# Attention max pass with the heads of a pair in two partition halves and 64-row matmuls

**Profiler page.** How to read it: one execution, slowest core, us unless ns; L and a number is a source line. 1 busy time by engine, 2 the same in 40 slices (tenths; PEclk the granted TensorE clock), 3 DMA queues, 4 the chain that set the end, 5 groups by cost and what they waited for, 6 DMA issues and landing times.

```text
span 2893.6 us, 41186 instructions; the slowest of 8 cores (2877.1 to 2893.6 us)
## 1 busy us (share of the span) xinstructions
PE 2705.6 (94%) x13328; PEld 1213.4 (42%) x13328; DVE 1112.5 (38%) x1734; ACT 1087.3 (38%) x1923; POOL 332.0 (11%) x307
## 2 busy tenths in 40 slices
PE   5899999998888799999999999999999999999798
PEld 2343344333333344444444444444444444444343
DVE  5888888887888635111010010110100100101345
ACT  1778777887777740211201202102112012021025
POOL 1000000110000211120120110111101101101001
PEclk8999999999999999999999999999999999999999
DMA  8441112333221655882784675577378279189558
GB/s 131 59 74 38 48 45 52 70 65 65 59 48 45 118 117 94 138 118 50 128 121 66 113 115 93 90 116 115 68 114 139 44 117 160 24 137 145 132 143 294
DMA packets 153542, 282.73 MB, mean 98 GB/s; under 512 B 15232, under 2 KB 80896, under 8 KB 153344
## 3 DMA queue, kind: packets, MB, share of 16 engines
q0 software_dynamic: 126432, 212.86, 46.9%
q1 hardware_dynamic: 24608, 58.85, 6.2%
q10 hardware_dynamic: 2304, 8.39, 0.8%
HBM read 356.52 MB, written 75.50 MB: 149 GB/s over the span
## 4 chain that ended last, share of the span: by engine, by line
PE 80%; DVE 6%; ACT 4%; issue 4%; DMA 4%; POOL 0%; DVEq 0%; SPq 0%; ACTq 0%; POOLq 0%
PE ps L639 30%; PE ps L614 29%; PE ps L554 5%; PE ps L527 5%; PE ps L498 5%; DVE mx L872 3%; ACT E L1149 3%; PE ps L359 2%; DMA xTs<-xT 1%; PE ps L410 1%; PE ps L411 1%; DMA y<-ffna 1%; PE ps L567 1%; DVE zt L697 1%; DMA out<-y 1%
## 5 line engine op out<-in xcount | busy, mean ns | idle before, releaser
L639 PE MATMUL ps<-w2h,hT 128*128 128x512 bf16 x4096 | 897.9, 379 | 32.2 <-ACT hT L1163 17.3
L614 PE MATMUL ps<-xinT,w1p 128*128 128x512 bf16 x4096 | 891.7, 379 | 4.7 <-DVE xinT L919 2.4
L1163 ACT ACTIVATE hT<-ps 128x512 bf16<-128x512 f32 x512 | 305.1, 597 | 1485.9 <-PE ps L614 1469.8
L1149 ACT ACTIVATE E<-ps 128x512 bf16<-128x512 f32 x1024 | 594.0, 594 | 147.4 <-PE ps L554 105.3
L872 DVE TENSOR_REDUCE mx<-ps 128x1 f32<-128x1024 f32 x512 | 618.1, 1222 | 62.4 <-PE ps L527 49.7
L639 PEld LDWEIGHTS ps<-w2h,hT 128*128 128x128 bf16 x4096 | 396.8, 98 | 504.7 <-issue 41.0
L614 PEld LDWEIGHTS ps<-xinT,w1p 128*128 128x128 bf16 x4096 | 399.0, 98 | 484.4 <-issue 8.2
L1042 DVE TENSOR_SCALAR y<-ps,g 128x512 f32<-128x512 f32 x120 | 90.0, 750 | 1040.2 <-PE ps L639 1035.3
L527 PE MATMUL ps<-latZ,qs 128*128 128x512 bf16 x1024 | 386.2, 381 | 38.0 <-DVE mx L872 17.7
L554 PE MATMUL ps<-qs,latS 128*128 128x512 bf16 x1024 | 388.5, 379 | 25.0 <-ACT E L1149 22.3
L498 PE MATMUL ps<-E,lv 128*128 128x512 bf16 x1024 | 388.4, 379 | 10.2 <-ACT E L1149 4.4
(11 more groups left out here) (196 smaller groups left out, 1038.4 us busy)
## 6 DMA issues: line engine op xcount, KB each, us to landing
w2h<-w POOLq DMA_DIRECT2D x15, 4096.0 KB, 40.0
w1p<-w POOLq DMA_DIRECT2D x29, 2048.0 KB, 16.8
xt<-x SPq DMA_DIRECT2D x32, 512.0 KB, 3.8
ffna<-zt SPq DMA_DIRECT2D x30, 512.0 KB, 5.0
l<-ffna SPq DMA_DIRECT2D x24, 512.0 KB, 10.0
xTs<-xT POOLq DMA_DIRECT2D x16, 512.0 KB, 19.9
out<-l ACTq DMA_DIRECT2D x16, 512.0 KB, 11.1
xg<-zt POOLq DMA_DIRECT2D x30, 256.0 KB, 3.2
```

What stands on the lines that cost most here:

```text
L614: mm = t.matmul(ps[n % 3], w1_sb[j // 8][:, k, (j % 8) * 128:(j % 8 + 1) * 128], xinT_sb[:, k, :], start=(k == 0), stop=(k == 7))
L639: mm = t.matmul(ps[3 + n % 2], hT_sb[:, fc, sp * 128:(sp + 1) * 128], w2_sb[dc][:, fc, :], start=(fc == 0), stop=(fc == 31))
L1149: c.activation(out=E_sb[:, n % 8, :], in_=ps[n % 2], func=AF.Exp, scale=1.0 / 16.0).then_inc(s_exp, 1)
L1163: c.activation(out=hT_sb[:, j, :], in_=ps[n % 3], func=AF.Gelu).then_inc(s_ge, 1)
```

**Timings so far.**

- median of 3 runs: 2889.4 us (2887.86 to 2889.6)
- the profiled execution's own time: 2895.26 us
- its span on the slowest core: 2893.6 us
- PE, DVE, ACT busy over the span: 2705.6, 1112.5, 1087.3 us
- PE, DVE, ACT busy from 300 to 600 us: 280.48, 245.63, 236.37 us
- PE, DVE, ACT busy from 600 to 900 us: 260.20, 249.51, 222.72 us

**Computes.**

```
# 16 sequences of 2048 tokens, width 1024, 8 heads of 256, key/value latent of 64
q = (x @ Wq.T).reshape(b, t, 8, 256)
kv_latent = x @ Wkv_down.T                      # 64 wide
k = (kv_latent @ Wk_up.T).reshape(b, t, 8, 256)
v = (kv_latent @ Wv_up.T).reshape(b, t, 8, 256)
scores = einsum('bqhd,bkhd->bhqk', q, k) / 16
attn = softmax(scores)                          # needs the maximum of each row
x = layernorm(x + einsum('bhqk,bkhd->bqhd', attn, v) @ Wo.T)
# then a feed-forward layer of 8 experts (top 512 tokens each), residual, layernorm
```

**Patch.** The queries of even heads stay in partitions 0 to 63 and those of odd heads go to partitions 64 to 127; a second latent tile `latR` holds the latent in its upper half and the row of ones in row 0. A slot of the max pass now holds 512 columns of two heads: two matmuls of 64 rows, one in each half of the partitions, stand next to each other in TensorE's program, each writing a PSUM bank of its own, at every second place of the step. The numbers of max matmuls (1024) and of slots (512) stay the same. VectorE reduces a slot to two maxima for each partition. Both heads of a pair get their maxima at the end of the second of two steps; the two transpositions, one copy and eight small DMAs follow in every second step, in the step just ahead of the pair's first.

```diff
-    latZ = [at(f"latZ{b}", [128, T], BF16, (R4, R5 + 8 * KB)[b] + 4 * KB) for b in range(NB)]
+    latR = [at(f"latR{b}", [128, T], BF16, (R4, R5 + 8 * KB)[b] + 4 * KB) for b in range(NB)]
...
-                    t.wait_ge(s_tc, min(g + 2, NR))
+                    t.wait_ge(s_tc, min(g // 2 + 1, NR // 2))
...
-                        j, kh, hb = kp // 4, kp // 2 % 2, kp % 2
-                        k0 = kh * 1024 + hb * 512
+                        ra, j, kc = r2 // 2 * 2, r2 % 2 * 2 + kp // 8, kp // 2 % 4
                         n = SLOT[("max", s, kp // 2)]
-                        if hb == 0:
+                        if kp % 2 == 0:
                             free_slot(n)
-                        mm = t.matmul(pw[n % 2][:, hb * 512:(hb + 1) * 512], q_sb[:, r2 % 8, j * 128:(j + 1) * 128],
-                                      latZ[batch(r2)][:, k0:k0 + 512], start=True, stop=True)
-                        if hb == 1:
-                            mm.then_inc(s_p1, 1)
+                            t.matmul(pw[n % 2][:, 0:512], q_sb[0:64, ra % 8, j * 128:(j + 1) * 128],
+                                     latS[batch(r2)][0:64, kc * 512:(kc + 1) * 512], start=True, stop=True)
+                            t.matmul(pw[n % 2][:, 512:1024], q_sb[64:128, (ra + 1) % 8, j * 128:(j + 1) * 128],
+                                     latR[batch(r2)][64:128, kc * 512:(kc + 1) * 512], start=True,
+                                     stop=True).then_inc(s_p1, 1)
...
-                        if s >= -2 and s + 2 < NR:
-                            t.wait_ge(s_neg, s + 3)
-                            t.transpose(psb[6 + (s + 1) % 2][:, 0:128], neg_sb[:, s % 2, :],
-                                        id_sb[:, :]).then_inc(s_tt, 1)
+                        if s % 2 == 1 and -1 <= s < NR - 1:
+                            t.wait_ge(s_neg, (s + 1) // 2 + 1)
+                            for h in range(2):
+                                mm = t.transpose(psb[6 + (s + 1) % 2][:, h * 128:(h + 1) * 128], neg_sb[:, h, :],
+                                                 id_sb[:, :])
+                            mm.then_inc(s_tt, 1)
...
-                        t.matmul(ps[n % 2], latS[batch(s)][:, kp * 128:(kp + 1) * 128], q_sb[:, s % 8, :], start=True,
+                        lat = latS[batch(s)] if s % 2 == 0 else latR[batch(s)]
+                        t.matmul(ps[n % 2], lat[:, kp * 128:(kp + 1) * 128], q_sb[:, s % 8, :], start=True,
                                  stop=True).then_inc(s_s, 1)
...
-                    v.tensor_copy(q_sb[0:64, (2 * i + 1) % 8, :], bank[64:128, 0:512]).then_inc(s_p1v, 1)
+                    v.tensor_copy(q_sb[64:128, (2 * i + 1) % 8, :], bank[64:128, 0:512]).then_inc(s_p1v, 1)
...
-                        v.reduce_max(mx_sb[:, r2 % 2, j // 2, j % 2:j % 2 + 1], pw[n % 2],
-                                     axis=AX.X).then_inc(s_p1v, 1)
+                        v.reduce_max(mx_sb[:, r2 // 2 % 2, :, r2 % 2 * 2 + j // 4, j % 4],
+                                     pw[n % 2].rearrange("p (h k) -> p h k", h=2), axis=AX.X).then_inc(s_p1v, 1)
...
-                if s + 2 < NR:
-                    y.wait_ge(s_tc, s + 3)
-                    for j in range(4):
-                        y.dma_start(out=q_sb[64:65, (s + 2) % 8, j * 128:(j + 1) * 128],
-                                    in_=tT_sb[j:j + 1, s % 2, :]).then_inc(s_mr[s % 2], 16)
+                if s % 2 == 1 and -1 <= s < NR - 1:
+                    y.wait_ge(s_tc, (s + 1) // 2 + 1)
+                    for h in range(2):
+                        row = 64 if h == 0 else 0
+                        for j in range(4):
+                            y.dma_start(out=q_sb[row:row + 1, (s + 1 + h) % 8, j * 128:(j + 1) * 128],
+                                        in_=tT_sb[j:j + 1, h, :]).then_inc(s_mr[h], 16)
```

More of the change, by code:

```diff
@@ L278, in build @@
     sm_sb = keep("sm", [128, 2, 16], F32, 128)
-    mx_sb = keep("mx", [128, 2, 4, 2], F32, 64)
+    mx_sb = keep("mx", [128, 2, 2, 4, 4], F32, 256)
     neg_sb = keep("neg", [128, 2, 128], BF16, 512)
@@ L538, in tensor_prog @@
                             gate_product(side[:, 256:264], first_job(s)[1]).then_inc(s_z, 1)
-                        if s == -2:
+                        if s == -1:
                             t.wait_ge(s_pjv, 5)
                             t.wait_ge(s_cst, 3 * 16)
-                        if s >= -2 and s + 2 < NR:
-                            t.wait_ge(s_neg, s + 3)
-                            t.transpose(psb[6 + (s + 1) % 2][:, 0:128], neg_sb[:, s % 2, :],
-                                        id_sb[:, :]).then_inc(s_tt, 1)
+                        if s % 2 == 1 and -1 <= s < NR - 1:
[4 more added lines that the diff above has]
+                            mm.then_inc(s_tt, 1)
                         if s == DIG0 + NRAD + 3:
@@ L660, in vector_prog @@
                 v.memset(latS[b][64:65, :], 1.0).then_inc(s_init, 1)
-                v.memset(latZ[b][64:128, :], 0.0).then_inc(s_init, 1)
+                own(v.memset(latR[b][0:64, :], 0.0))
+                v.memset(latR[b][0:1, :], 1.0).then_inc(s_init, 1)
                 v.memset(lv_sb[b][:, :, 0:64], 1.0).then_inc(s_init, 1)
@@ L677, in vector_prog @@
             v.wait_ge(s_pja, 5)
-            v.tensor_copy(latZ[0][0:64, :], latS[0][0:64, :]).then_inc(s_lz, 1)
+            v.tensor_copy(latR[0][64:128, :], latS[0][0:64, :]).then_inc(s_lz, 1)
             v.wait_ge(s_pj, 7)
-            v.tensor_copy(q_sb[0:64, 1, :], ps[4][64:128, :]).then_inc(s_pjv, 1)
+            v.tensor_copy(q_sb[64:128, 1, :], ps[4][64:128, :]).then_inc(s_pjv, 1)
             for i in range(2, 4):
@@ L877, in vector_prog @@
                         side = 6 + (s + 1) % 2
[L878 to L882, removed]
+                        if s % 2 == 1 and -1 <= s < NR - 1:
+                            m = (s + 1) // 2
+                            v.wait_ge(s_tt, m + 1)
+                            for h in range(2):
+                                v.wait_ge(s_mr[h], m * 64)
+                            v.tensor_copy(tT_sb[0:4, :, :].rearrange("p h q -> p (h q)"),
+                                          psb[side][0:4, 0:256]).then_inc(s_tc, 1)
                         if first_job(s) is not None and first_job(s)[0] == "z":
@@ L890, in vector_prog @@
                             places(0, ps[side])
-                if r2 < NR:
+                if r2 < NR and r2 % 2 == 1:
                     v.wait_ge(s_p1v, DVE_AT[SLOT[("max", s, 7)]])
-                    v.reduce_max(neg_sb[:, r2 % 2, 0:4], mx_sb[:, r2 % 2, :, :], axis=AX.X,
+                    v.reduce_max(neg_sb[:, :, 0:4], mx_sb[:, r2 // 2 % 2, :, :, :], axis=AX.X,
                                  negate=True).then_inc(s_neg, 1)
@@ L898, in vector_prog @@
                     v.wait_ge(s_p1a, ACT_AT[SLOT[("x", 21, 2)]])
-                    v.tensor_copy(latZ[1][0:64, :], latS[1][0:64, :]).then_inc(s_lz, 1)
+                    v.tensor_copy(latR[1][64:128, :], latS[1][0:64, :]).then_inc(s_lz, 1)
                 if s == DIG0 - 2:
@@ L1219, in gpsimd_prog @@
             load_wq(3)
-            g.memset(q_sb[64:128, :, :], 0.0).then_inc(s_qz, 1)
+            for r in range(8):
+                z = g.memset(q_sb[64:128, r, :] if r % 2 == 0 else q_sb[0:64, r, :], 0.0)
+            z.then_inc(s_qz, 1)
             g.dma_start(out=wv_sb[:, :, :], in_=wvp_d[:, :, :]).then_inc(s_wv, 16)
```

**Estimate beforehand.** The prediction took TensorE to set the pace in the attention stage, with VectorE close behind. It summed 2889 + 60 (changes of rows) + 20 (late copies) - 20 (hidden in existing waits) to about 2950 us, between 2850 and 3015.

**Outcome.** Slower: a run takes 2.2% more time than it did.

The kernel after takes 2953.6 us against 2889.5 us: the ratio is 1.0221 with a 95% interval of 1.0201 to 1.0241, so it is slower by 64 us. (Some executions, of either kernel, fall into a state with a lower clock on one die; they are left out of every time and ratio here, and with the one such run of after its median is 2953.9 us.) All of the loss lies ahead of the feed-forward stage: its first matmul starts at 1095.1 us in the trace of after and at 1028.2 us in that of before.

The account below looks back on a forecast made before the run.

Parts of the forecast that it names:

- the changes between 128 and 64 rows: Attention-stage slots: matmul overlap lost at both changes, 2 x 0.17 us; net 0.12 us more a slot, about 60 us.
- 20 us for the copies: Attention stage, first head of each pair: last row copy lands 0.7 us late in 32 pairs, about 20 us.
- 20 us hidden: Attention stage: some 20 us of the 80 us added hide in waits that exist already.
- What running side by side saved: Max matmuls of a slot: if both array halves truly work at once, 0.21 us less a slot.

**Why the time was right and its sum was not.**

The change made the kernel 2.2% slower, 2953.6 us against 2889.5 us, and the main cause is the late row copies, the small DMAs that bring the negated maxima into the query tile: TensorE waits 75 us for them, and runs at half its clock behind the longer waits. With the copies sent to a tile that nothing reads, no score matmul waiting for them, and all else kept, 64-row pairs included, the kernel took 2867.9 us. The 64-row matmuls themselves changed next to nothing: with the same pairs over all 128 rows it took 2948.1 and 2949.3 us, and without the wait 2868.9 us against 2867.9 us.

The prediction said 2950 us, from 60 us for the changes between 128 and 64 rows, 20 us for the copies, and 20 us hidden. The total was right by luck: neither term of 60 us and of 20 us was, and their errors cancelled. Of the 20 us that were to hide in waits that existed already, the traces show 8: TensorE's waits for VectorE and ScalarE up to 1100 us went from 106 to 98 us.

- **The changes of rows: the step that failed.** The prediction took the whole overlap of successive matmuls, 0.17 us, as lost at both changes, 0.34 us against the 0.21 us that two matmuls side by side save, so 0.12 us of loss a slot (0.13 by these rounded figures). Measured in the timeline, the change into 64 rows costs 0.10 us and the one out of them 0.11 us. That is what the pair saves: value matmul and pair take 0.63 us, where three matmuls took 0.64 us. The term is near zero, not 60 us: between pairs of 64 and of 128 rows lay 5 us with the wait and 1 us without it. That the changes cost this by themselves was seen in the kernel before with each max matmul cut to 64 rows and no partner: 0.86 us for three matmuls where 0.65 stood, and 3005 us in all. The Trainium skill, TensorEngine Tiling, Key Properties, says that different tiles can execute matmuls in parallel and that changing the tiling mode drains TensorE; the traces agree with the first, with equal starts of a pair, and show 0.10 us lost at each change. That this loss is a drain is not shown, and it is not the whole overlap of 0.17 us that the prediction took a drain to cost.

- **What running side by side saved, the changes of rows took back.** Each pair stood between matmuls of 128 rows, so each 0.21 us won was followed by 0.21 us paid.

- **The copies: right in mechanism, four times too small.** The prediction saw that the maxima of a pair's first head now come half a step ahead of their use and not a step and a half, and put 0.7 us of lateness on each of 32 pairs, 20 us in all. The trace of after has 75 us, mostly waits of several microseconds, up to 5.3. The timeline shows one: transposed at 523.80, copied to SBUF at 524.91, issued from 525.25, in use at 533.35, 4.50 us late. What failed is the landing time: the sizing took the median over the stage of before, 1.7 us. In the very kernel step whose timeline it read, the four copies took 4.1 to 6.0 us to land, median 5.1, and the fourth, issued at 509.8, landed near 515.8, some 5 us after the 510.72 at which it would be needed. Nobody waited for it there. Beside those copies two pieces of the weights `w1`, 256 KB each, had been issued, and after the change it is pairs with such company that wait: the 12 pairs from 489 to 875 us waited 51.6 us with a median landing of 4.2 us, and the 8 pairs from 250 to 470 us, without `w1` but with the same eight copies a pair, 5.5 us with a median of 1.7 us. From 528.5 to 533.3 us the DMA engines were 92% busy at 177 GB/s. That the other transfers made the copies late is read from these stretches; a run with `w1` moved away was not tried.

- **What the prediction left out: the clock behind a long wait.** After each of two waits of 5.3 and 4.5 us, TensorE ran for about 4.8 us at a granted clock of 0.51 and 0.50, its lower level of 1.2 GHz. Twelve matmuls took what some 22 take at 2.4 GHz, about 2.2 us lost each time. Behind all 12 waits from 489 to 875 us, of 2.3 to 5.3 us, the clock was 0.50 to 0.53 for at least 2.4 us; behind five waits of 0.5 to 1.2 us it stayed at 1.00. From 600 to 900 us the granted clock was 0.92; without the wait it was 0.99. How the 86 us that came back without the wait divide between the wait and the clock was not separated, nor is it a plain sum: TensorE's waits for VectorE and ScalarE came to 98 us with the wait and to 106 us without it.

- **What stays open.** Without the wait the kernel is 0.9% faster than before (0.9913, 0.9893 to 0.9933), with 64-row pairs or without them. All of it lies ahead of the feed-forward stage, whose first matmul starts at 1004.2 us (1003.5 us over 128 rows) and at 1028.2 us before. So something in the rest of the change, the order of the max matmuls or the half as many copies and final reductions on VectorE, is worth some 25 us; the loss of 64 us is what the wait and its clock cost, some 86 us, less this gain. Which of them it is was not tried, nor a schedule that keeps the maxima and gives the copies a step more.

**What to carry to other kernels.**

When a change batches small results, follow the first consumer of the batch: the producer now ends later for it, and slack of a step and a half can become half a step without any engine doing more work. Size such a chain by the landings in the step where it will run and beside the transfers that share it (4.2 us here, and 1.7 us where no weights were loaded), not by the median over a stage in which nobody waited, and add the clock that TensorE loses behind a long wait (half of it for 2.4 us or more here). A single pair of 64-row matmuls between 128-row matmuls wins 0.21 us and pays 0.21 us here; whether longer runs of 64-row pairs would pay the two changes only once was not tried.

**What the runs showed of the hardware.**

A matmul of 64 rows between matmuls of 128 rows was slower than one padded with zeros to 128 rows: it took 0.21 us more in the timeline, and the kernel 3005 us against 2888 us (one run, with a lower clock from 60 to 120 us besides). The weight loads show where it may go. In one slot of after the value matmul (L500) starts at 508.54, the pair (L529, L531) at 508.85, the next score matmul (L560) at 509.17 and the next value matmul at 509.40. The loads for them stand so:

```profile
508.32 0.10 PEld L500 LDWEIGHTS ps<-E,lv 128*128 128x128 bf16 x1
508.85 0.09 PEld L529 LDWEIGHTS ps<-latS,qs 64*128 64x128 bf16 x1 [0.42 <-issue]
508.85 0.09 PEld L531 LDWEIGHTS ps<-latR,qs 64*128 64x128 bf16 x1
509.17 0.10 PEld L560 LDWEIGHTS ps<-qs,latS 128*128 128x128 bf16 x1 [0.23 <-issue]
509.29 0.10 PEld L500 LDWEIGHTS ps<-E,lv 128*128 128x128 bf16 x1
```

At a change of rows the weight load is recorded with its own matmul (508.85, and 509.17), while the one for the value matmul of 509.40 stands ahead of it, at 509.29. A load takes 0.09 to 0.10 us, as much as each change costs; whether the load put behind the change is the whole of that cost was not tried.
